# The last pass of a four-layer graph network: products and gate steps in another order

### What does this kernel compute?

```python
A = adj - diag(d)                       # d is the diagonal of adj
node_support = concat([(A > 0) @ h, (A < 0) @ h], axis=1)
edge_output = gru_cell(node_support, h, w_ih_e, w_hh_e, b_ih_e, b_hh_e)
edge_support = gat(h, A, A, W_gat, a_gat)     # two scores a row, softmax over the row, (att * A) @ (h @ W_gat)
node_output = gru_cell(edge_support, h, w_ih_n, w_hh_n, b_ih_n, b_hh_n)
x = x + d[:, None] * edge_output + d[:, None] * node_output
```

### What does the change do?

In `pass2`, TensorE makes the plain products of two units and then the mask products of both, where it took plain and mask products unit by unit. The hidden gates now come after the last mask products of a block, and the last block takes its second unit's plain products ahead of the gates. VectorE's first six masks, instead of four, are made ahead, and the gate steps stand at other places between the masks; d5 and d6 come together, ahead of masks 14 and 15 of the block. Line numbers in the diff are those of the file.

```diff
--- before.py
+++ after.py
@@ -458,35 +458,38 @@
             def pass2():
                 pe.wait_ge(rows_ready, 2 * NB - 1)
                 for b in range(NB - 1):
-                    for j in range(UN):
-                        if j == 0 and b > 0:
-                            pe.wait_ge(acc_saved, 2 * NB + 2 * b - 1)
-                        if b == 0 and j == UN - 1:
-                            pe.wait_ge(rows_ready, 2 * NB)
-                        plain_products(b * UN + j)
-                        if j == 0 and b > 0:
-                            gates_above(b - 1)
-                            attended_gates(b - 1)
-                        if j == 2:
-                            if b > 0:
-                                pe.wait_ge(t_ready, b)
-                            else:
-                                pe.wait_ge(rows_ready, 2 * NB)
-                                open_banks(4, 8)
-                            turn_h3(b, 0)
-                        if j == UN - 1:
-                            hidden_gates(b)
-                        mask_products(b * UN + j)
+                    k = b * UN
+                    if b > 0:
+                        pe.wait_ge(acc_saved, 2 * NB + 2 * b - 1)
+                    plain_products(k)
+                    plain_products(k + 1)
+                    if b > 0:
+                        gates_above(b - 1)
+                        attended_gates(b - 1)
+                    mask_products(k)
+                    mask_products(k + 1)
+                    plain_products(k + 2)
+                    if b == 0:
+                        pe.wait_ge(rows_ready, 2 * NB)
+                    plain_products(k + 3)
+                    if b > 0:
+                        pe.wait_ge(t_ready, b)
+                    else:
+                        open_banks(4, 8)
+                    turn_h3(b, 0)
+                    mask_products(k + 2)
+                    mask_products(k + 3)
+                    hidden_gates(b)
                 last_block(NB - 1)
 
             def last_block(b):
                 k = b * UN
                 pe.wait_ge(acc_saved, 2 * NB + 2 * b - 1)
                 plain_products(k)
+                plain_products(k + 1)
                 gates_above(b - 1)
                 attended_gates(b - 1)
                 mask_products(k)
-                plain_products(k + 1)
                 mask_products(k + 1)
                 mask_products(k + 2)
                 pe.wait_ge(t_ready, b)
@@ -952,32 +955,28 @@
                 return dve.tensor_tensor(X[:, t, :], X[:, t, :], RH[:, k], ALU.add)
 
             def pass2():
-                for m in range(4):
-                    mask(m)
+                def masks(b, lo, hi):
+                    for m in range(b * UN * UC // 2 + lo, min(b * UN * UC // 2 + hi, PER * UC // 2)):
+                        mask(m)
+
+                masks(0, 0, 6)
                 tail2(NB - 1)
-                for k in range(PER):
-                    b, j = divmod(k, UN)
+                for b in range(NB):
                     t = slice((b - 1) * IT, b * IT)
-                    ahead = range(4 * (k + 1), min(4 * (k + 2), PER * UC // 2))
-                    for m in ahead[0:2]:
-                        mask(m)
                     if b > 0:
-                        if j == 0:
-                            d1(b - 1, t, G4, IT)
-                        if j == 1:
-                            d2(b - 1, t, IT)
-                            d3(b - 1, G4, IT, False)
-                        if j == 2 and b < NB - 1:
-                            d5(b - 1, t, IT)
-                    for m in ahead[2:4]:
-                        mask(m)
+                        d1(b - 1, t, G4, IT)
+                    masks(b, 6, 8)
                     if b > 0:
-                        if j == 1:
-                            d4(b - 1, G4, IT)
-                        if j == 2:
-                            if b == NB - 1:
-                                d5(b - 1, t, IT)
-                            d6(t, IT)
+                        d2(b - 1, t, IT)
+                        d3(b - 1, G4, IT, False)
+                    masks(b, 8, 10)
+                    if b > 0:
+                        d4(b - 1, G4, IT)
+                    masks(b, 10, 14)
+                    if b > 0:
+                        d5(b - 1, t, IT)
+                        d6(t, IT)
+                    masks(b, 14, 22)
                 v, t = NB - 1, slice((NB - 1) * IT, NB * IT)
                 d1(v, t, G4, IT)
                 d2(v, t, IT)
```

### What did one profiled run look like?

How to read it: one execution, slowest core, us unless ns; L and a number is a source line. 1 busy time by engine, 2 the same in 40 slices (tenths; PEclk the granted TensorE clock), 3 DMA queues, 4 the chain that set the end, 5 groups by cost and what they waited for, 6 DMA issues and landing times.

```text
span 607.1 us, 6307 instructions
## 1 busy us (share of the span) xinstructions
PE 572.1 (94%) x2218; PEld 259.3 (43%) x2218; DVE 381.0 (63%) x746; ACT 219.8 (36%) x332; POOL 21.8 (4%) x46
## 2 busy tenths in 40 slices
PE   0899999999999999999979998999999999999992
PEld 0344434444344443344325432454545454554551
DVE  5699999970679652386973033638574856758473
ACT  5899569494993800000000000023131222313131
POOL 0000000000000000000000000001110202010100
PEclk9999999999999999999999999999999999999998
DMA  8999897999993009999489993688797988887000
GB/s 330 426 364 413 334 390 288 370 361 357 388 429 135 0 13 403 430 430 386 185 315 429 432 429 152 235 307 304 287 340 287 344 297 336 316 315 277 9 10 9
DMA packets 13524, 180.01 MB, mean 297 GB/s; under 512 B 1584, under 2 KB 1712, under 8 KB 2736
## 3 DMA queue, kind: packets, MB, share of 16 engines
q1 hardware_dynamic: 13104, 178.51, 74.5%
q0 software_dynamic: 384, 1.05, 0.5%
HBM read 178.51 MB, written 1.05 MB: 296 GB/s over the span
## 4 chain that ended last, share of the span: by engine, by line
PE 74%; DVE 13%; DMA 6%; ACT 4%; issue 1%; DVEq 1%; SPq 0%; POOL 0%; ACTq 0%
PE PS L346 26%; PE PS L440 19%; PE PS L453 11%; DVE tally L762 8%; PE PS L385 7%; DMA ring<-in_at 5%; PE PS L334 2%; ACT H_buf L570 2%; PE PS L422 2%; PE PS L416 2%; PE PS L428 2%; ACT pos L581 1%; DMA X<-in_x 1%; PE PS L307 1%; PE PS L305 1%
## 5 line engine op out<-in xcount | busy, mean ns | idle before, releaser
L346 PE MATMUL PS<-ring,H_buf 128*128 128x512 f32 x512 | 225.0, 599 | 18.7 <-ACT H_buf L570 16.9
L346 PEld LDWEIGHTS PS<-ring,H_buf 128*128 128x128 f32 x512 | 97.3, 192 | 140.3 <-issue 135.7
L762 DVE SCALAR_TENSOR_TENSOR tally<-ring,tally 128x2048 bf16<-128x2048 f32 x56 | 128.4, 2292 | 4.5
L581 ACT ACTIVATE pos<-ring 128x2048 fp32r<-128x2048 f32 x64 | 122.3, 1911 | 5.1
L440 PE MATMUL PS<-ring,H_buf 128*64 128x512 f32 x512 | 116.9, 598 | 1.1 <-issue 1.1
L863 DVE TENSOR_SCALAR pos<-ring 128x1024 fp32r<-128x1024 f32 x128 | 81.5, 693 | 31.9 <-PE PS L453 28.4
L385 PE MATMUL PS<-ring,H_buf 128*64 128x512 f32 x384 | 85.0, 595 | 3.5 <-DMA ring<-in_at 3.5
L453 PE MATMUL PS<-pos,H3HL 128*128 128x512 f32 x256 | 67.9, 407 | 0.0
L440 PEld LDWEIGHTS PS<-ring,H_buf 128*64 128x64 f32 x512 | 34.0, 136 | 67.3 <-issue 67.3
L453 PEld LDWEIGHTS PS<-pos,H3HL 128*128 128x128 f32 x256 | 45.8, 188 | 21.5 <-issue 11.5
L385 PEld LDWEIGHTS PS<-ring,H_buf 128*64 128x64 f32 x384 | 26.5, 137 | 56.9 <-issue 50.0
(11 more groups left out here) (119 smaller groups left out, 340.7 us busy)
## 6 DMA issues: line engine op xcount, KB each, us to landing
ring<-in_at SPq DMA_DIRECT2D x83, 2048.0 KB, 9.8
ring<-in_at SPq DMA_DIRECT2D x4, 512.0 KB, 7.6
W<-in_weights SPq DMA_DIRECT2D x1, 1044.0 KB, 14.8
out<-X POOLq DMA_DIRECT2D x8, 128.0 KB, 5.5
X<-in_x SPq DMA_DIRECT2D x1, 768.0 KB, 6.4
X<-in_x SPq DMA_DIRECT2D x1, 256.0 KB, 3.1
T<-in_biases SPq DMA_DIRECT2D x1, 225.0 KB, 15.4
```

The source lines that it names most:

```text
L346: ins = pe.matmul(PS[:, bank, :], H_buf[:, u * UC + q, (0, D)[k - 1]:(2 * D, 3 * D)[k - 1]], ring[:, slot, q, :], start=first and q == 0, ...
L581: nc.scalar.activation(pos[:, 0:4, :], ring[:, uses[n][3], h * 4:h * 4 + 4, :], ACT.Sign, accum_out=sgn_col[:, 2 * n + h:2 * n + h + 1]).t ...
L762: ins = dve.scalar_tensor_tensor(tally4[:], A, 0.0, tally4[:], ALU.is_gt, ALU.add)
```

### What were the times without the change?

| | before |
|---|---|
| median of three runs | 608.87 us (608.51 to 609.59) |
| profiled execution, its own time | 609.23 us |
| its span in the trace | 607.1 us |
| TensorE (PE) busy over the span | 572.1 us, 94% |
| VectorE (DVE) busy | 381.0 us, 63% |
| ScalarE (ACT) busy | 219.8 us, 36% |
| plain products of the last pass (L440), 512 records | 116.9 us busy |
| mask products of the last pass (L453), 256 records | 67.9 us busy |
| masks (L863), 128 instructions | 81.5 us busy, 693 ns each |
| mean granted TensorE clock | 0.996 of full |

### What did the forecast say?

The prediction took TensorE to bound the last pass; six blocks +5.4, block 0 -0.9, last block +4.5 and +3.5 sum to +12.5 us, leaning high by half a microsecond, so 621 us, range 615 to 626.

### Did it help?

The edit cost 1.8% of the run time.

The changed kernel takes 619.33 us (median of four runs, 618.99 to 620.91) against 608.95 of the kernel before: 1.0175 times as long, 95% interval 1.0162 to 1.0188. The profiled execution has a span of 617.5 us, against 607.1.

What follows compares the result with a forecast made beforehand.

Steps and rivals of the forecast that it cites:

- TensorE bounds the last pass, without gaps: Last pass, kernel before: TensorE takes 27.06 us from one block's first mask products to the next's, without a visible gap.
- The last masks come late, and by this mechanism: Each block's last two masks come after d5 and d6, done near 16.1 us; hidden gates start near 16.95.
- A block takes 28.0 us, 0.9 more than before, six times: Six blocks with gates: 28.0 us against 27.06, from VectorE's 14.05 us stretch, +5.4 in all; 26.1 without the masks' lateness.
- Switches cost 0.35 us each, 0.9 a block: Last pass, TensorE: a mask-to-plain switch costs 0.35 us; three such and two smaller ones go, about 0.9 us a block.
- The last block, +4.5 and +3.5: Last block: hidden gates at 16.95 us instead of 12.44, +4.5; one plain unit moves ahead of the first masks, once, +3.5.
- The sum, 621 against 619.33: Whole kernel: terms sum to +12.5 us, estimates lean high by half a microsecond, so 621 us.

### Why was the prediction right in its direction, and which of its steps missed?

The main cause of the longer time is one place in VectorE's program. The last two masks of each block stand behind the gate steps d5 and d6, and TensorE, which now makes the mask products of two units in a row, has to wait for them in every one of seven blocks. With these two masks moved ahead of d5 and d6, and nothing else, the kernel took 609.44 us instead of 619.33. That left it even with the kernel before; a further 5.4 us lay in the last block's second unit of plain products, which went ahead of the gates and so covers no wait for masks any more: with that put back as well the kernel took 604.07 us, 4.8 less than before. (Put back alone, with d5 and d6 still ahead of the masks, it gave back only 2.3 us: 616.99.) The 4.8 us are what the longer rows, with fewer switches between plain and mask products, are worth; no run joined rows of one kind alone.

From span to span the change costs 617.5 - 607.1 = 10.4 us. By stretches between the same instructions in both traces:

| stretch | foretold | measured |
|---|---|---|
| last pass, block 0, up to the first gates_above (L422) | +2.6 | +2.64 |
| six blocks with gates, from the first gates_above to the seventh | +5.4 | +2.95 |
| last block, from gates_above to the hidden gates (L416) | +4.5 | +3.84 |
| from there to the end | 0 | +0.02 |
| the passes ahead, which the change does not touch | 0 | +0.95 |

- *TensorE bounds the last pass, without gaps.* Right of the kernel before. From 400 us on the view of its waits has one line, 0.7 us ahead of the last attended gates.
- *The last masks come late, and by this mechanism.* Right. The hidden gates were foretold 16.95 us after the first mask products; they came after 16.90 in one block and 16.27 in the next.
- *A block takes 28.0 us, 0.9 more than before, six times.* This is the step that missed. (Its own terms, 16.95 to the hidden gates, then 1.5, 7.05 and 2.58, add up to 28.08, so that they made it +1.0.) The six blocks took 27.60, 27.35, 27.65, 27.98, 27.37 and 27.36 us, 27.55 on the mean, so the term is +2.95 and not +5.4. The estimate took VectorE's stretch from one block of the kernel before and got 14.05 us; the changed kernel shows 13.46 in the block from 521 us on and 14.10 in the one from 493 us on. The block it was read from was a dear one: there d5's four operations took 0.94 + 0.85 us while GpSimd cleared a diagonal (500.89 to 502.95), where other blocks show 0.75 + 0.76; and the stretch held a wait of VectorE for a mask product, 0.19 us. Without both, 14.05 would have been 13.58, and the block about 27.6 by the same terms.
- *Switches cost 0.35 us each, 0.9 a block.* Too high. Two rows of eight mask products took 2.07 + 2.04 us, one row of sixteen takes 3.88 (495.93 to 499.81), so a switch behind masks gives back 0.23. Two plain units took 3.58 each, together 7.02, so 0.14 there. The 0.35 rested on 0.213 us for a product within a row; the two row lengths give 0.228. Two switches of each kind go from a block, 0.74 us by these rows, and with the two masks moved a block takes 26.34 us, 0.72 less than before, where 26.1 had been foretold. The rows show the mask products with a stationary side of 128*128 and the plain ones with 128*64. The page "TensorEngine Tiling (Array Packing)" of the Trainium skill says, under Tiling Modes, that changing the tiling mode drains TensorE. The trace agrees that going from one kind to the other costs something, 0.14 to 0.23 us; that a drain is the reason no run here shows.
- *The last block, +4.5 and +3.5.* The plain unit that moved ahead of the first masks came out right: block 0's +2.64 is the unit's 3.51 us (half of 7.02) less 0.87 for the longer rows. The other was +3.84, too high by the same 0.67 us in VectorE's stretch (16.28 against 16.95). In the same block TensorE's clock fell to half, which was not foretold and cost the changed kernel nothing, since it waited 1.11 us for the next mask afterwards.
- *The sum, 621 against 619.33.* The prediction took its terms for too high by half a microsecond; two were so by 3.1 us together, and 0.95 us from the passes ahead the other way: the same instruction at the start of the last pass lies at 378.77 us in the kernel before, at 379.72 in the changed one and between 378.48 and 380.63 in the other runs, so that this is scatter of the first two passes. That the sum came within 1.7 us is in part luck.

One reading of the profile needs care. The view of the waits gives 0.59 to 0.61 us of idle time for three of the blocks of about 27.36 us, but without the wait a block takes 26.34: it costs 1.0. The row of sixteen with the wait in it took 4.92 us from its first product to the hidden gates (535.27 to 540.19), the row without it 3.90. Some 0.7 us of the difference lies ahead of the wait's end: the first twelve and the wait took 3.65 us (535.27 to 538.92), where three quarters of 3.90 are 2.93. That is more than the idle time, since matmuls are pipelined and the modelled end of the last one reaches into the standstill, which so counts as busy. The other 0.3 us lies behind: the last four took 1.27 us to the next start, where a quarter of 3.90 is 0.98, because the weight loads of the last two wait again, 0.30 us, for mask 15. Nor does the busy time of 572 us before and after mean the same work: with both moves back, and the same products, TensorE was busy 567.9 us.

### What carries over to other kernels?

When an engine's work is gathered into longer rows to save switches, look up what each row now wants at once, and put the work of the producing engine in the order in which it is wanted; what no engine waits for soon (here d5 and d6, which end in the additions into the output) goes behind it. Sum the producer's steps between the first and the last item of the row, and compare with the consumer's time to the same item: here, as an estimate, 13.5 to 14.1 us from mask 6 to the end of d6 against about 12.5 that a block without a wait allows (13.46 less the 1.0 that the wait cost). A stretch that is taken as an estimate should be read from several repetitions, not from one; and the last repetition, where no work follows that could cover a wait, needs a sum of its own.

### What did the runs show of the hardware that was not expected?

TensorE's clock fell within the last block, behind the first of its three waits. The changed kernel, granted clock (PEclk) and TensorE's busy time by stretches of 2 us:

```profile
582.00:584.00 2.00, 0.62 (x3) 1.00 0.00 0
584.00:586.00 2.00, 1.28 (x4) 1.00 0.00 0
586.00:588.00 2.00, 0.64 (x2) 0.50 0.00 0
...
590.00:592.00 2.00, 2.00 (x10) 0.50 0.00 0
592.00:594.00 2.00, 0.89 (x4) 0.79 0.00 0
594.00:596.00 2.00, 2.00 (x12) 1.00 0.18 66
```

TensorE was busy 0.62 of the 2 us from 582 and 1.28 of those from 584: it waited 2.11 us, made four products, and from 586 on, where its second wait began, it had half the clock, 1.2 GHz, until the stretch from 592 to 594, though it was busy all of 590 to 592. Four mask products whose masks were there were busy for 2.08 us (from 590.47), against 1.20 at full clock in the run with TensorE's old order and VectorE's new one (from 582.38). The Trainium skill's page "TensorE: Matmul & The Clock Gate", Part 1, names two states, half and full rate; the trace agrees, with 0.50 and 1.00 in these rows. The single waits of 0.59 to 1.24 us in the middle blocks left the clock at 1.00. It is a second price of a wait, and it falls due where the next work does not wait itself: 1.25 us on the hidden gates in the run that had only the last block's plain unit put back, 0.56 in the run with TensorE's old order, both behind a wait of 3.20 us.

VectorE's d5, four operations with both inputs in SBUF, took 0.94 + 0.85 us in exactly those two of the six blocks in which GpSimd cleared a diagonal of the ring at the same time (from 478.33 and from 505.94 us), 0.75 + 0.76 in the four others, and it was the same two blocks in the kernel before. The page "SBUF — State Buffer" of the Trainium skill, under Who interferes with whom, says that a VectorE instruction with two SBUF inputs contends with a GpSimd instruction that reads SBUF; the trace agrees in that the operations grow, by 0.28 us for the four. In the second of these blocks d6 of the changed kernel stood still for another 0.43 us (ahead of 509.48), for which the profile names no releaser; its cause stays open. The changed kernel's first block with gates, 27.60 us, met a clear elsewhere (414.04 to 415.97): a pair of masks and the small step behind it took 1.43 and 0.25 us there, 1.30 and 0.17 in the next block.
